# First linear layer of a graph network beside a sort: mean folded into the weights, deviation moved to the degree scale, GpSimd left out

## The edit

The mean is taken out of the weights: two constant matrices (identity less 1/256, and -1/256) are multiplied by the weights once, at the start, so that raw rows times the new weights give what centred rows gave. The rows are no longer divided by their deviation; the bias, multiplied by the deviation of each row, is written into the PSUM bank by ScalarE, the matrix products are added onto it, and the division is put into the scale by degree in `stage_sum_out`. GpSimd does nothing for the layer and makes its constants directly after its masks. ScalarE's sums and squares are spread between its copies instead of lying in groups ahead of them, and the VectorE reciprocals between the compare steps are gone. VectorE starts on the `src` half of the keys without waiting for `dst`.

```diff
-        xn = k.sb(c, "xn", [P, 3, D], fp32)
-        xnT = k.sb(c, "xnT", [P, 2, KD, P], fp32)
+        xT = k.sb(c, "xT", [P, 2, KD, P], fp32)
+        centre = k.sb(c, "centre", [P, 2, P], fp32)
...
             @block.gpsimd
...
+                step(pool.tensor_scalar(centre[:, 0, :], k.ident[:, :], -1.0 / D, None, ALU.add))
+                step(pool.memset(centre[:, 1, :], -1.0 / D))
                 pool.sem_inc(mask_made, 1)
-
-                def biased(i):
-
-                    pool.wait_ge(h_used, i + 1)
-                    pool.tensor_tensor(x[:, i, :], x[:, i, :], bias[:, :], ALU.add)
-
-                pool.wait_ge(w_in, 32)
-                for q in range(groups):
-                    pool.wait_ge(rstd_made, q + 1)
-                    for i in range(q * PB, (q + 1) * PB):
-                        if i >= 3:
-                            pool.wait_ge(t_done, i - 2)
-                        pool.tensor_scalar(xn[:, i % 3, :], x[:, i, :], below[:, i:i + 1], rstd[:, i:i + 1],
-                                           ALU.add, ALU.mult).then_inc(xn_ready, 1)
-                        if i >= 4:
-                            biased(i - 4)
-                for i in range(NB - 4, NB):
-                    biased(i)
...
             @block.vector
...
-                dve.wait_ge(edges_in, 32)
                 src, dst = node[:, 0, :], node[:, 1, :]
+                dve.wait_ge(src_in, 16)
+                step(ts(low[:, :], src, P - 1, 9, ALU.bitwise_and, ALU.logical_shift_left))
                 step(ts(bucket[:, 0, :], src, 7, None, ALU.logical_shift_right))
+                step(ts(bucket[:, 0, :], bucket[:, 0, :], float(TILES), float(HIGH), ALU.mult, ALU.add))
+                dve.wait_ge(dst_in, 16)
...
-                        if stages % 8 == 5 and stages // 8 < groups:
-                            inverse_of(stages // 8)
...
             @block.scalar
...
+                def begun_rows(i):
+
+                    if i % PB == 0:
+                        act.wait_ge(sd_made, i // PB + 1)
+                    if i >= 2:
+                        act.wait_ge(h_used, i - 1)
+                    nc.scalar.mul(pH[i % 2], bias[:, :], sd[:, i:i + 1]).then_inc(h_begun, 1)
...
-                moments_of(0)
-                for q in range(groups):
-                    if q < groups - 1:
-                        moments_of(q + 1)
-                    for i in range(q * PB, (q + 1) * PB):
-                        turned_rows(i)
-                        if i:
-                            linear_rows(i - 1)
-                linear_rows(NB - 1)
+                act.wait_ge(centred, 1)
+                for t in range(KD):
+                    nc.scalar.copy(wt[:, t, :], pW[t]).then_inc(wt_made, 1)
+                def moments_of(q, first, last):
+
+                    for n in range(first, last):
+                        if n < PB:
+                            total_of(q * PB + n)
+                        elif n == PB:
+                            means_of(q)
+                        elif n <= 2 * PB:
+                            square_of(q * PB + n - PB - 1)
+                        else:
+                            roots_of(q)
+
+                ALL = 2 * PB + 2
+                moments_of(0, 0, ALL)
+                act.wait_ge(bias_in, 16)
+                for i in range(2):
+                    turned_rows(i)
+                    begun_rows(i)
+                for i in range(NB):
+                    linear_rows(i)
+                    if i + 2 < NB:
+                        turned_rows(i + 2)
+                        begun_rows(i + 2)
+                    q, at = divmod(i + 9, PB)
+                    if q < groups:
+                        moments_of(q, 0 if i == 0 else ALL * at // PB, ALL * (at + 1) // PB)
...
             @block.tensor
...
+                for t in range(KD):
+                    for j in range(KD):
+                        last = nc.tensor.matmul(pW[t], centre[:, 0 if j == t else 1, :], wt[:, j, :], start=(j == 0),
+                                                stop=(j == KD - 1))
+                last.then_inc(centred, 1)
...
                 turn(0)
+                turn(1)
+                pe.wait_ge(wt_made, KD)
                 for i in range(NB):
-                    if i < NB - 1:
-                        turn(i + 1)
-                    pe.wait_ge(xnT_ready, i + 1)
-                    if i >= 2:
-                        pe.wait_ge(h_used, i - 1)
+                    pe.wait_ge(xT_ready, i + 1)
+                    pe.wait_ge(h_begun, i + 1)
                     for t in range(KD):
-                        last = nc.tensor.matmul(pH[i % 2], xnT[:, i % 2, t, :], wt[:, t, :], start=(t == 0),
-                                                stop=(t == KD - 1))
+                        last = nc.tensor.matmul(pH[i % 2], xT[:, i % 2, t, :], wt[:, t, :], start=False, stop=False,
+                                                skip_group_check=True)
                     last.then_inc(h_done, 1)
+                    if i < NB - 2:
+                        turn(i + 2)
...
+                scaled(nc.vector.reciprocal(scale[:, :], k.sd[:, :]))
                 dve.wait_ge(root_ready, 1)
                 scaled(nc.vector.reciprocal(k.dinv[:, :], k.dinv[:, :]))
+                scaled(tt(scale[:, :], scale[:, :], k.dinv[:, :], ALU.mult))
                 dve.sem_inc(dinv_ready, 1)
                 for i in range(NB):
                     dve.wait_ge(hi_ready, i + 1)
-                    nc.vector.scalar_tensor_tensor(m_parts[:, i, 1, :], h[:, i, :], k.dinv[:, i:i + 1],
+                    nc.vector.scalar_tensor_tensor(m_parts[:, i, 1, :], h[:, i, :], scale[:, i:i + 1],
...
-                    nc.scalar.mul(m_parts[:, i, 0, :], h[:, i, :], k.dinv[:, i:i + 1]).then_inc(hi_ready, 1)
+                    nc.scalar.mul(m_parts[:, i, 0, :], h[:, i, :], scale[:, i:i + 1]).then_inc(hi_ready, 1)
```

More of the change, by code:

```diff
@@ L202, in stage_sort @@
         squares = k.sb(c, "a_squares", [P, NB], fp32)
-        sd = k.sb(c, "a_sd", [P, NB], fp32)
-        rstd = k.sb(c, "a_rstd", [P, NB], fp32)
+        sd = k.sd
         junk = k.sb(c, "a_junk", [P, PB, D], fp32)
-        xn = k.sb(c, "xn", [P, 3, D], fp32)
-        xnT = k.sb(c, "xnT", [P, 2, KD, P], fp32)
+        xT = k.sb(c, "xT", [P, 2, KD, P], fp32)
+        centre = k.sb(c, "centre", [P, 2, P], fp32)
         pT = k.ps(c, "sT", [P, COLS])
@@ L211, in stage_sort @@
         pH = [pB[:, (i + 2) * 512:(i + 2) * 512 + D] for i in range(2)]
+        pW = pH
         x_in = [k.sem(f"a_x_in{i}") for i in range(groups)]
[L213 to L218, removed]
+        (x_zeroed, w_in, bias_in, mask_made, pown, sums_made, below_made, squares_made, sd_made, centred, wt_made, t_done,
+         xT_ready, h_begun, h_done, h_used) = map(k.sem, (
+             "a_x_zeroed", "a_w_in", "a_bias_in", "a_mask_made", "a_pown", "a_sums_made", "a_below_made", "a_squares_made",
+             "a_sd_made", "a_centred", "a_wt_made", "a_t", "a_xT", "a_h_begun", "a_h", "a_h_used"))
+        src_in, dst_in, lane_made, own, lanes_sorted, across_in, across_sorted, back_in, side_ready = map(k.sem, (
+            "t_src_in", "t_dst_in", "t_lane_made", "t_own", "t_lanes_sorted", "t_across_in", "t_across_sorted", "t_back_in",
             "t_side_ready"))
@@ L235, in _ @@
             def _(sp):
-                for j, name in enumerate(("src", "dst")):
-                    sp.dma_start(node[:, j, :], k.ins[name].rearrange("(p n) -> p n", n=HELD)).then_inc(edges_in, 16)
+                for j, (name, came) in enumerate((("src", src_in), ("dst", dst_in))):
+                    sp.dma_start(node[:, j, :], k.ins[name].rearrange("(p n) -> p n", n=HELD)).then_inc(came, 16)
                 sp.dma_start(wt[:, :, :], k.ins["L0_gnn_Wt"].rearrange("(t p) n -> p t n", p=P)).then_inc(w_in, 16)
-                sp.dma_start(bias[:, :], row(k.ins["L0_gnn_b"])).then_inc(w_in, 16)
+                sp.dma_start(bias[:, :], row(k.ins["L0_gnn_b"])).then_inc(bias_in, 16)
                 for q in range(groups - 1):
@@ L326, in _ @@
                 nc.vector.memset(key[:, 1, :], lost)
-                dve.wait_ge(edges_in, 32)
                 src, dst = node[:, 0, :], node[:, 1, :]
+                dve.wait_ge(src_in, 16)
+                step(ts(low[:, :], src, P - 1, 9, ALU.bitwise_and, ALU.logical_shift_left))
                 step(ts(bucket[:, 0, :], src, 7, None, ALU.logical_shift_right))
+                step(ts(bucket[:, 0, :], bucket[:, 0, :], float(TILES), float(HIGH), ALU.mult, ALU.add))
+                dve.wait_ge(dst_in, 16)
                 step(ts(bucket[:, 1, :], dst, 9, None, ALU.logical_shift_right))
-                step(ts(bucket[:, 0, :], bucket[:, 0, :], float(TILES), float(HIGH), ALU.mult, ALU.add))
                 step(tt(bucket[:, 0, :], bucket[:, 0, :], bucket[:, 1, :], ALU.add))
                 step(ts(bucket[:, 0, :], bucket[:, 0, :], LOW, None, ALU.logical_shift_left))
```

(55 more changed lines are left out.)

## The program it belongs to

```python
def _layernorm(x, axis=-1, eps=1e-05):
    m = jnp.mean(x, axis=axis, keepdims=True)
    v = jnp.var(x, axis=axis, keepdims=True)
    return (x - m) / jnp.sqrt(v + eps)

def _L0_gnn_ref(node_embed, edges, W, b):
    h = node_embed @ W.T + b
    src, dst = edges[:, 0], edges[:, 1]
    deg = jax.ops.segment_sum(jnp.ones_like(src, dtype=h.dtype), src, num_segments=N) + 1.0
    dinv = deg ** (-0.5)
    m = h * dinv[:, None]
    agg = jax.ops.segment_sum(m[dst], src, num_segments=N) + m
    return agg * dinv[:, None]

x = x + _L0_gnn_ref(_layernorm(x, axis=-1), edge_index_t, L0_gnn_W, L0_gnn_b)
# then a slice-attention layer, a mean-aggregation layer and a routed expert layer
```

## The kernel as it stood

| | |
|---|---|
| time, median of 3 runs | 4458.35 us (4456.27 to 4464.19) |
| profiled execution | 4458.16 us, span 4456.7 us |
| PE / VectorE / ScalarE / GpSimd busy | 3549.7 / 3024.4 / 1429.7 / 675.2 us |
| busy from 60 to 120 us: PE / VectorE / ScalarE / GpSimd | 35.71 / 59.21 / 33.61 / 57.65 us |
| busy from 240 to 300 us: PE / VectorE / ScalarE / GpSimd | 12.15 / 55.56 / 4.31 / 0.00 us |
| last op of the sort starts | 484.17 us |

### One profiled run, no edit

The page is one execution under the profiler, slowest core; times in us unless marked ns, Lnnn a source line. Parts: engine busy times, 40 slices in busy tenths (PEclk is TensorE's granted clock), DMA queues, the critical chain, the costliest instruction groups (busy, mean ns, idle before and its releaser), DMA issues. The chain is left out here.

```text
span 4456.7 us, 56764 instructions
## 1 busy us (share of the span) xinstructions
PE 3549.7 (80%) x17082; PEld 2489.4 (56%) x17151; DVE 3024.4 (68%) x4039; ACT 1429.7 (32%) x2622; POOL 675.2 (15%) x597
## 2 busy tenths in 40 slices
PE   3521266666665999999799988999978999959997
PEld 2311122222223666666566746888845888848887
DVE  8999888888896343343387636777743777765665
ACT  4300277777776222222132220000011111114443
POOL 6700200000000000000022050000021000015664
PEclk8655598988998999999899899999989999979999
DMA  2000155555556777677400137777756999953331
GB/s 76 0 0 0 48 186 186 194 181 180 191 190 200 226 238 236 224 238 236 141 0 0 50 125 283 293 301 306 296 204 252 335 336 336 337 183 103 94 87 47
DMA packets 452378, 795.64 MB, mean 179 GB/s; under 512 B 21381, under 2 KB 416735, under 8 KB 432798
## 3 DMA queue, kind: packets, MB, share of 16 engines
q1 hardware_dynamic: 411298, 719.52, 46.5%
q0 software_dynamic: 20976, 55.40, 4.4%
q10 hardware_dynamic: 19980, 19.27, 1.2%
HBM read 575.83 MB, written 221.01 MB: 179 GB/s over the span
## 5 line engine op out<-in xcount | busy, mean ns | idle before, releaser
L786 PE MATMUL acc<-wide,hot 128*128 128x512 bf16 x2140 | 581.1, 421 | 282.5 <-ACT acc L742 115.9
L997 PE MATMUL cS<-m_parts,turned 128*128 128x512 f32 x2401 | 707.4, 416 | 0.8
L695 DVE TENSOR_TENSOR wide<-ramp,twice 128x8192 bf16<-128x8192 bf16 x138 | 609.8, 4418 | 0.0
L786 PEld LDWEIGHTS acc<-wide,hot 128*128 128x128 bf16 x2208 | 232.3, 105 | 631.1 <-issue 491.1
L1746 PE MATMUL fA<-u_parts,f_piece 128*128 128x512 f32 x2401 | 556.0, 392 | 20.8 <-DMA f_piece<-counts 20.7
L1980 PE MATMUL rA<-u_parts,r_piece 128*128 128x512 f32 x2401 | 546.6, 390 | 14.3 <-DMA r_piece<-counts 14.3
L1746 PEld LDWEIGHTS fA<-u_parts,f_piece 128*128 128x128 f32 x2401 | 451.6, 189 | 116.0 <-DMA f_piece<-counts 22.2
L1980 PEld LDWEIGHTS rA<-u_parts,r_piece 128*128 128x128 f32 x2401 | 451.8, 188 | 109.6 <-DMA r_piece<-counts 15.6
L930 DVE CAST turned<-cT 128x512 fp32r<-128x512 bf16 x294 | 202.5, 689 | 417.1 <-PE cT L984 415.8
L997 PEld LDWEIGHTS cS<-m_parts,turned 128*128 128x128 f32 x2401 | 408.5, 190 | 56.5 <-DVE turned L930 4.5
L739 ACT ACTIVATE line<-acc 128x1024 f32<-128x1024 f32 (+1 forms) x343 | 318.2, 928 | 178.9 <-PE acc L786 177.9
(11 more groups left out here) (367 smaller groups left out, 4698.6 us busy)
## 6 DMA issues: line engine op xcount, KB each, us to landing
rows<-counts SPq DMA_DIRECT2D x49, 3200.0 KB, 12.3
counts<-line SPq DMA_DIRECT2D x270, 512.0 KB, 2.9
r_piece<-counts SPq DMA_DIRECT2D x75, 1536.0 KB, 8.6
f_piece<-counts SPq DMA_DIRECT2D x25, 3200.0 KB, 10.9
f_piece<-counts SPq DMA_DIRECT2D x25, 3072.0 KB, 10.0
r_piece<-counts SPq DMA_DIRECT2D x25, 1664.0 KB, 8.8
h_raw<-in_L_ffn_w SPq DMA_DIRECT2D x16, 1024.0 KB, 6.4
rest<-p_res POOLq DMA_DIRECT2D x14, 896.0 KB, 5.1
```

Source lines behind the costliest of these rows:

```text
L695: tt(by_two(made[:, par, :, :]), over(k.ramp[:, lowest:lowest + w], BATCH, w), k.twice[:, j, cols, :].unsqueeze(2).to_broadcast([P, BATCH, ...
L786: last = nc.tensor.matmul(places[:, bass.ds(slot, 1), :].rearrange("p a n -> p (a n)").bitcast(fp32), hot[:, par, s, :], wide[:, par, s, : ...
L997: last = nc.tensor.matmul(pS[par][:, :, :].rearrange("p a d -> p (a d)"), tile[:, n, :], m_parts[:, b, :, :].rearrange("p a d -> p (a d)") ...
```

## Timing with the edit

New time over old: 0.9918, so faster.

The changed kernel takes 4419.19 us in the median of 8 runs (4406.85 to 4435.99), the kernel before 4458.09 us beside it (8 runs, 4449.20 to 4465.29). The medians are 38.9 us apart. The ratio is 0.9918 with a 95% interval of 0.9904 to 0.9932, that is 37 us less (30 to 43 us). The profiled execution has a span of 4417.0 us against 4456.7 us, 39.7 us less.

What follows compares the result with a forecast made beforehand. VectorE's compare steps were taken to set the end of the sort stage, lengthened by GpSimd's contention for SBUF. The sum 4458.35 - 37 - 1.5 + 0.3 + 1 gave about 4421 us, range 4413 to 4433.

Steps and rivals of the forecast that it cites:

- The contention of the two engines for SBUF: Sort beside the first layer: GpSimd's layer work lengthens VectorE's compare steps; an 800-wide pair takes 1.93 us before GpSimd starts.
- The stretch from the first compare step to the first transposable block: VectorE's sort steps: 170.6 us shrink to about 133.5 us at quiet pitches, 37 us less, seven small reciprocals included.
- The start on `src` before `dst`: Start of VectorE's sort: beginning on src before dst has landed may give another 1 to 3 us.
- The two small ops of the degree scale: Degree scale on VectorE: two added small ops cost about 0.3 us.
- The wait for the layer: Sort's first transposes, near 163 us, need all 49 layer blocks, ending between 143 and 167 us: 0 to 5 us, taken 1.
- TensorE's time per block: First layer on TensorE: 2.3 us a block, from 13.8 us busy for 36 instructions, six per block, beside clock 0.50.
- four block-wide copies: First layer on ScalarE: with these and moment ops it needs about 2.3 us a block.
- The strongest way to end slower: First layer: round trip per block nearer 3.8 us, layer ends at 216 us, kernel about 4472 us; chance of slower 0.02.

## Looking back

### Why the prediction was right

**The main cause.** The kernel is 38.9 us faster in the medians (4458.09 to 4419.19 us; 30 to 43 us by the interval) because GpSimd no longer reads SBUF while VectorE runs the sort's compare steps, which have both inputs in SBUF and set the end of the stage. With GpSimd's layer work alone taken out of the old kernel (normalization and bias are then missing), the first transpose of the keys came at 165.9 us in place of 202.2 us, and the kernel took 0.9929 (0.9913 to 0.9946) of the old time. With 98 GpSimd ops that nobody waits for put into the new kernel, half of them with one input and half with two, the transpose came 29.8 us later and the time could no longer be told from that of the old kernel (ratio 0.9995, 0.9985 to 1.0004). With 150 memsets there instead, GpSimd 56.6 of 60 us busy, the 1024-wide ops kept 1223 ns and the one run took 4421.23 us. In the old kernel a pair of layer ops on GpSimd lengthened a compare step by 0.77 us (3.16 us in place of 2.39 at 1024 columns); 49 such pairs would make 37.7 us, an estimate, and the steps together got 37.0 us shorter. The long step in VectorE's timeline of the old kernel:

```profile
149.85 1.46 DVE L301 TENSOR_TENSOR key<-key 128x1024 f32<-128x1024 f32 x1
...
151.24 1.74 DVE L303 TENSOR_TENSOR key<-key 128x1024 f32<-128x1024 f32 x1
...
153.01 1.47 DVE L301 TENSOR_TENSOR key<-key 128x1024 f32<-128x1024 f32 x1
```

**The contention of the two engines for SBUF** was taken from long and short copies of the same step in one trace, and that step of the prediction held. In the old kernel, before GpSimd began, an 800-wide pair took 1.93 us with ScalarE at work, and a 1024-wide pair 2.39 us after GpSimd's end. The Trainium skill, on its page SBUF — State Buffer (section Who interferes with whom), says that a VectorE instruction with two SBUF inputs contends with a GpSimd instruction that reads SBUF, and not with one that only writes. The runs agree: 1223 ns for a 1024-wide op beside memsets, 1.74 us for the second op of a pair beside reading ops.

**The forecast sum, term by term.** The stretch from the first compare step to the first transposable block was to shrink from 170.6 to 133.5 us; it is 133.55 us, the seven small reciprocals gone with the rest. With GpSimd's work alone taken out, and the reciprocals still there, it was about 134 us. The start on `src` before `dst` was to give 1 to 3 us, counted as 1.5; the first compare step is 2.4 us earlier. In the changed kernel's trace `src` let VectorE begin at 12.88 us and `dst` at 19.38 us (18.70 us before), and three ops of 1.03 us each fitted between them. The two small ops of the degree scale were to cost 0.3 us; from the degree sum to VectorE's first op on the layer's rows it is 3.10 us in place of 2.64, 0.5 us more. The measured terms give -37.0 - 2.4 + 0.5 = -38.9 us. That the forecast of 4421 us came within 2 us of the median is closer than the runs can tell: their interval is 13 us wide.

**The wait for the layer** is the term that was mis-sized. The layer was forecast to end between 143 and 167 us, with 1 us waited; it ended at 122.6 us and TensorE waited 40.5 us for keys, so the term is 0. Two paces were taken too slow. TensorE's time per block, 2.3 us, was taken from a stretch of the old kernel at a granted clock of 0.50, the lower of its two levels (1.2 GHz). From 60 to 120 us TensorE was now busy for 42.8 us in place of 35.7 and the granted clock was 1.00 (2.4 GHz) in place of 0.75; four matmuls of a block took 1.10 us. GpSimd's leaving alone did not do that: with its work taken out of the old kernel, TensorE was busy 41.3 us of that stretch, yet the granted clock was 0.78. TensorE stood still there for up to 5.5 us between groups of seven blocks, waiting for the reciprocal behind ScalarE's moments; in the changed kernel, where the moments are spread, its longest wait in that stretch was 0.9 us. ScalarE paced the layer, at 58.8 of 60 us busy and 1.9 us a block, not the 2.3 us assumed from four block-wide copies: it does three (the transposed rows, the bias, the result) and the two moment ops. The slip cost nothing because this path has 40 us to spare. The strongest way to end slower was a round trip of 3.8 us per block; at 1.9 us it was far off.

**Why nothing was given back.** ScalarE took over the bias and TensorE was kept busier, but neither slowed VectorE: an 800-wide op is 0.99 us with both engines at work. Behind the sort the stages simply start earlier; VectorE begins `stage_tally` at 445.96 us in place of 485.92 us, 40.0 us earlier, and the span is 39.7 us shorter. From there to its end the program took 3971.0 us, in place of 3970.8.

### What to carry to other kernels

When VectorE is the limit and works on two SBUF inputs, work on GpSimd beside it is not free even if nobody waits for it: look in the trace for the same VectorE instruction in stretches with and without GpSimd, and multiply the difference in pitch by the count. Moving the work to an engine with time to spare pays by that amount, as long as the new owner's chain ends before the slow path needs it. Where something must stay on GpSimd, the runs here favour ops that only write, and one input over two. VectorE ops with a single SBUF input were not tried beside GpSimd's reads.

### What the runs showed of the hardware

- The price for VectorE went by the GpSimd op and did not grow with the width of VectorE's own op, at the two widths compared. A GpSimd pair of idle ops (one with one input, one with two, 128x256 each) added 0.61 us to a compare step of 1024 columns (3.00 against 2.39 us) and the same 0.61 us to one of 800 (2.54 against 1.93 us). By the difference of two runs, a one-input op cost 0.14 us and a two-input op about 0.47 us.
- The delay goes both ways, and it is unequal. With one-input ops alone on GpSimd, each engine did 57 instructions from 60 to 120 us, one for one. A GpSimd op took 0.41 us at its shortest, but 1.02 us in the mean from 40 to 70 us, beside 800-wide VectorE ops, and 1.25 us from 126 to 142 us, beside 1024-wide ones: GpSimd's pace followed VectorE's instructions. VectorE was held up by only 0.14 us an op, a third of GpSimd's shortest time. The Trainium skill, on its page SBUF — State Buffer (section SBUF: two separate sides), says of such a pair of instructions that the one which starts first gets the shared ports "for the whole instruction; the other fully blocks". GpSimd's side of the trace is in line with that. VectorE's is not, if the 0.41 us is taken as the length of GpSimd's instruction: two compare ops and two such ops in turn would need 2.39 + 0.82 = 3.21 us, and the pitch was 2.67 us. The records do not show the port itself, so for what part of its instruction GpSimd holds it stays open.
- The layer's own normalization, whose two scalars per row come from SBUF, took GpSimd 1.29 us in the median; the idle op of the same size with constants took 1.00 us. In the old kernel a GpSimd pair cost VectorE about 0.77 us (a pitch of 3.16 us at 1024 columns), in place of 0.61 us. That the scalars' reads are the difference was not tried.
